# Layer 1 of a two-layer block: gates two units ahead, products of d and of the trace on GpSimd

## The diff under test

Gates are computed two units ahead, with three buffers of `xnT` and `fi` in place of two. GpSimd forms t and d of the next unit, and then takes c2M and c1M of the current one from VectorE; for c1M, ScalarE supplies t-1. D and E, the squares of d, move into `pD` in PSUM. VectorE loses c1M and c2M, and its double-width pM becomes pM2 and pM1; g comes ahead of `apply_f`. ScalarE takes the softplus ahead of the sigmoids, and squares the trace of the next unit at the end of the squares. `a_sum` and `start` now wait for the sigmoids of the unit two ahead.

```diff
-P_STEPS = "fs p nt d".split()
-V_STEPS = "m1 m2 g nT c1M v T2 c1N c2N b4 e4 pN c2M b a pM beta alpha w av n1 n2".split()
+P_STEPS = "fs p nt d c2M c1M".split()
+V_STEPS = "m1 m2 g nT v T2 c1N c2N b4 e4 pN b a pM2 pM1 beta alpha w av n1 n2".split()
 V = {n: i + 1 for i, n in enumerate(V_STEPS)}
 KV = len(V_STEPS)
-A_STEPS = "ev fi0 fi1 sp tt st D E TT sT sq".split()
-A = {n: i + 1 for i, n in enumerate(A_STEPS)}
-KA = len(A_STEPS)
-KP = len(P_STEPS)
+A_STEPS = "ev D E TT sT sq tt st t1 sp fi0 fi1".split()
...
+        NG = 3
+        xnT = [sb(f"xnT{i}", [P, SW, P]) for i in range(NG)]
+        fi = [sb(f"fi{i}", [P, SW, 2 * C]) for i in range(NG)]
...
+        D, E = pD[:, 0, :], pD[:, 1, :]
...
+        a_order, a_at = [], {}
+        for u in range(-2, UNITS):
+            for name in A_STEPS:
+                unit = u + {"ev": 2, "tt": 1, "st": 1, "t1": 1, "sp": 1, "fi0": 2, "fi1": 2}.get(name, 0)
+                if 0 <= unit < UNITS:
+                    a_order.append((name, unit))
+                    a_at[name, unit] = len(a_order)
+
         def an(u, name):
-            return u * KA + A[name] if u >= 0 else 0
+            return a_at[name, u] if u >= 0 else 0
+
+        p_order, p_at = [], {}
+        for u in range(-1, UNITS):
+            for name in P_STEPS:
+                unit = u + (0 if name in ("c1M", "c2M") else 1)
+                if 0 <= unit < UNITS:
+                    p_order.append((name, unit))
+                    p_at[name, unit] = len(p_order)
 
         def pn(u, name):
-            return u * KP + P_STEPS.index(name) + 1
+            return p_at[name, u] if u >= 0 else 0
...
+                pe.wait_ge(a_done, an(u, "ev"))
+                after(pe, v_done, vn(u - 1, "e4"))
...
-                pe.wait_ge(a_done, an(u, "ev"))
-                after(pe, fm_done, u - 1)
-                half(u, 0)
-                delta(u)
-                turn(u)
-                after(pe, out_done, 2 * (u - 1))
-                half(u, 1)
+                def fresh(v, j):
+                    pe.wait_ge(a_done, an(v, "ev"))
+                    if j == 0:
+                        after(pe, fm_done, v - 2)
+                        after(pe, a_done, an(v - 1, "fi0"))
+                    else:
+                        after(pe, out_done, 2 * (v - 2))
+                        after(pe, a_done, an(v - 1, "fi1"))
+                    half(v, j)
+
+                if 0 <= u < UNITS:
+                    delta(u)
+                if u + 1 < UNITS:
+                    fresh(u + 1, 0)
+                if 0 <= u < UNITS:
+                    turn(u)
+                if u + 1 < UNITS:
+                    fresh(u + 1, 1)
...
+                after(pe, a_done, an(min(u + 2, UNITS - 1), "fi0"))
+                if u + 2 >= UNITS:
+                    pe.wait_ge(fm_done, u)
...
+                pe.wait_ge(a_done, an(min(u + 2, UNITS - 1), "fi1"))
+                if u + 2 >= UNITS:
+                    pe.wait_ge(out_done, 2 * u)
...
+            gates(-1)
             gates(0)
             for u in range(UNITS):
-                pe.wait_ge(a_done, an(u, "fi0"))
                 if u:
                     a_sum(u - 1)
                 b_sum(u)
-                pe.wait_ge(a_done, an(u, "fi1"))
                 if u:
                     start(u - 1, 0)
                     start(u - 1, 1)
-                if u:
                     finish(u - 1)
-                if u + 1 < UNITS:
-                    gates(u + 1)
+                gates(u + 1)
...
+            def delta(u):
+                act.wait_ge(pe_d, u + 1)
...
-                act.wait_ge(p_done, pn(u, "nt"))
-                square(tt, nt)
-                square(st, nt, scale=-1.0, bias=s["half"][:, :])
+                act.wait_ge(v_done, vn(u, "g"))
                 act.wait_ge(p_done, pn(u, "d"))
-                square(D, d)
+                square(D, d[u % 2])
...
+            def traces(u):
+                act.wait_ge(p_done, pn(u, "nt"))
+                after(act, v_done, vn(u - 1, "nT"))
+                square(tt, nt[u % 2])
+                after(act, p_done, pn(u - 1, "c2M"))
+                square(st, nt[u % 2], scale=-1.0, bias=s["half"][:, :])
+                after(act, p_done, pn(u - 1, "c1M"))
+                act.activation(t1, nt[u % 2], ACT.Identity, bias=s["minus"][:, :]).then_inc(a_done, 1)
+
             normalise(0)
             gates(0)
+            normalise(1)
+            traces(0)
+            delta(0)
+            gates(1)
             for u in range(UNITS):
+                if u + 2 < UNITS:
+                    normalise(u + 2)
                 squares(u)
                 if u + 1 < UNITS:
-                    normalise(u + 1)
+                    traces(u + 1)
                 if u:
                     take(u - 1)
                 if u + 1 < UNITS:
-                    gates(u + 1)
+                    delta(u + 1)
+                if u + 2 < UNITS:
+                    gates(u + 2)
...
+                v.wait_ge(a_done, an(u, "sp"))
+                step("g", lambda: tts(wc(SP), wc(flat(pD[:, :, :])), i_full, ALU.mult), True)
                 if u:
                     apply_f(u - 1)
-                v.wait_ge(a_done, an(u, "sp"))
-                step("g", lambda: tts(wc(SP), wc(flat(pD[:, :, :])), i_full, ALU.mult), True)
                 if u == 0:
                     wait_tables(v, tab_out)
                 v.wait_ge(a_done, an(u, "tt"))
                 v.wait_ge(p_done, pn(u, "d"))
-                step("nT", lambda: tsc(nT, d, 2.0, tt, ALU.mult, ALU.subtract))
-                step("c1M", lambda: tsc(c1M, nt, -1.0, d, ALU.add, ALU.mult))
+                step("nT", lambda: tsc(nT, d[u % 2], 2.0, tt, ALU.mult, ALU.subtract))
...
-                step("c2M", lambda: tsc(c2M, st, -0.25, d, ALU.add, ALU.subtract))
-                step("b", lambda: tsc(b_, pN2, 1.0, e4, ALU.add, ALU.subtract))
+                step("b", lambda: tsc(b_, pN2, 1.0, e4, ALU.add, ALU.subtract), True)
                 step("a", lambda: tsc(a_, pN1, 1.0, e4, ALU.add, ALU.subtract))
-                step("pM", lambda: tts(two("pM1"), view(b_, [0, 2], [1, HALF]), two("c1M"), ALU.mult))
-                step("beta", lambda: tts(beta, a_, pM2, ALU.add), True)
+                v.wait_ge(p_done, pn(u, "c1M"))
+                step("pM2", lambda: tsc(pM2, c2M, -0.25, b_, ALU.add, ALU.mult))
+                step("pM1", lambda: tts(pM1, b_, c1M, ALU.mult))
+                step("beta", lambda: tts(beta, a_, pM2, ALU.add))
...
+            def ahead(u):
 
                 tables = tab[u // B % 2]
-                fr, fim = fi[u % 2][:, :, 0:CH], fi[u % 2][:, :, CH:C]
-
-                def half(ap):
-                    return ap.rearrange("p (w c) -> p w c", c=CH)
-
+                fr, fim = fi[u % NG][:, :, 0:CH], fi[u % NG][:, :, CH:C]
                 if u % B == 0:
                     g.wait_ge(t_in[u // B % 2], (u // B // 2 + 1) * 16)
-                after(g, v_done, vn(u - 1, "n2"))
                 g.wait_ge(a_done, an(u, "fi1"))
+                after(g, v_done, vn(u - 2, "n2"))
+                after(g, p_done, pn(u - 1, "d"))
                 g.tensor_tensor(half(fs), fr, fim, ALU.add).then_inc(p_done, 1)
                 g.tensor_tensor(half(p), fr, fim, ALU.mult).then_inc(p_done, 1)
                 g.wait_ge(p_done, pn(u, "fs"))
-                g.tensor_tensor(nt, fs, tables[:, 0, :], ALU.mult).then_inc(p_done, 1)
+                g.tensor_tensor(nt[u % 2], fs, tables[:, 0, :], ALU.mult).then_inc(p_done, 1)
+                after(g, v_done, vn(u - 1, "nT"))
                 g.wait_ge(p_done, pn(u, "p"))
-                g.tensor_tensor(d, p, tables[:, 2, :], ALU.mult).then_inc(p_done, 1)
+                g.tensor_tensor(d[u % 2], p, tables[:, 2, :], ALU.mult).then_inc(p_done, 1)
+
+            def own(u):
+                g.wait_ge(a_done, an(u, "st"))
+                after(g, v_done, vn(u - 1, "pM1"))
+                g.tensor_tensor(c2M, st, d[u % 2], ALU.subtract).then_inc(p_done, 1)
+                g.wait_ge(a_done, an(u, "t1"))
+                g.tensor_tensor(c1M, t1, d[u % 2], ALU.mult).then_inc(p_done, 1)
 
             wait_tables(g, tab_out)
+            ahead(0)
             for u in range(UNITS):
-                middle(u)
+                if u + 1 < UNITS:
+                    ahead(u + 1)
+                own(u)
...
```

More of the change, by code:

```diff
@@ L148, in setup @@
         loaded, steps, placed = (ctx.enter_context(nc.semaphore(n)) for n in ("consts_in", "setup_steps", "parts_placed"))
-        STEPS = 15
+        STEPS = 16
         block = ctx.enter_context(nc.Block())
@@ L173, in _ @@
             step(v.memset(s["half"][:, :], 0.5))
+            step(v.memset(s["minus"][:, :], -1.0))
             step(v.memset(s["eps8"][:, :], 1e-8))
@@ L488, in layer0 @@
         tab = [staged_tab(s, i) for i in range(2)]
-        xnT = [sb(f"xnT{i}", [P, SW, P]) for i in range(2)]
-        fi = [sb(f"fi{i}", [P, SW, 2 * C]) for i in range(2)]
+        NG = 3
```

(73 more changed lines are left out.)

## The program it belongs to

```python
# layer 0 (in this title "layer 1", the first of two); Ar, Ai, Br, Bi are spectra of 7x7 kernels
forget_gate = sigmoid(x_ri @ Wf + bf + 2.0)
input_gate = sigmoid(x_ri @ Wi + bi)
delta = softplus(x_ri @ Wd + bd) * 0.1
Bx_r = Br * x_r - Bi_ * x_i
Bx_i = Br * x_i + Bi_ * x_r
inp_r = delta[..., :c] * input_gate[..., :c] * Bx_r
inp_i = delta[..., c:] * input_gate[..., c:] * Bx_i
def step(h_state, _):            # scanned T = 16 times from zero, per pixel and channel
    h_r, h_i = h_state
    Ah_r = Ar * h_r - Ai * h_i
    Ah_i = Ar * h_i + Ai * h_r
    return ((fg_r * Ah_r + inp_r, fg_i * Ah_i + inp_i), None)
x = x + concatenate([h_r, h_i])  # of _gn(x), a group norm
# then a second layer of convolution gates on _gn(x), untouched by the change
```

## The kernel as it stood

| what | before |
|---|---|
| median of 3 runs | 1279.92 us |
| the profiled execution's own time | 1275.29 us |
| its span | 1273.2 us |
| VectorE busy, 200 to 800 us (layer 0) | 583.3 of 600 us |
| TensorE busy, the same stretch | 550.8 of 600 us |
| ScalarE busy, the same stretch | 406.0 of 600 us |
| GpSimd busy, the same stretch | 144.0 of 600 us |
| granted TensorE clock, the same stretch | 1.00 |

### Its profile

How to read it: one execution, slowest core, us unless ns; L and a number is a source line. 1 busy time by engine, 2 the same in 40 slices (tenths; PEclk the granted TensorE clock), 3 DMA queues, 4 the chain that set the end, 5 groups by cost and what they waited for, 6 DMA issues and landing times. The chain is left out here.

```text
span 1273.2 us, 12924 instructions; the slowest of 8 cores (1262.8 to 1273.2 us)
## 1 busy us (share of the span) xinstructions
PE 1040.0 (82%) x4498; PEld 673.0 (53%) x4498; DVE 1009.1 (79%) x1414; ACT 767.1 (60%) x866; POOL 420.5 (33%) x355
## 2 busy tenths in 40 slices
PE   2856048899898989898898989852999999987996
PEld 2846025565555556565555555521454444447886
DVE  1578949999999999999999999952678888753443
ACT  0667836666767767666767667620367766774442
POOL 0155741313132221313131222301344444434775
PEclk9888568999999999999999999985899999997998
DMA  5768790214252052421522324019678877617997
GB/s 162 256 232 308 293 345 19 91 66 128 108 160 108 17 177 107 123 91 71 177 91 92 103 108 129 31 47 202 149 174 193 184 181 171 153 44 179 327 323 230
DMA packets 121071, 195.67 MB, mean 154 GB/s; under 512 B 3844, under 2 KB 96926, under 8 KB 113054
## 3 DMA queue, kind: packets, MB, share of 16 engines
q1 hardware_dynamic: 121006, 194.84, 51.1%
HBM read 122.73 MB, written 72.09 MB: 153 GB/s over the span
## 5 line engine op out<-in xcount | busy, mean ns | idle before, releaser
L999 PE MATMUL pC<-xn,tp 112*128 112x512 f32 x512 | 233.4, 610 | 0.0
L834 POOL TENSOR_TENSOR tmp<-fi 128x512 f32<-128x512 f32 x32 | 40.7, 1271 | 495.4 <-DVE n L812 483.0
L1184 POOL TENSOR_SCALAR xn<-xg,rstd_x,nmr_x 112x1024 f32<-112x1024 f32 (+1 forms) x128 | 105.8, 846 | 198.7 <-PE pC L999 114.2
L999 PEld LDWEIGHTS pC<-xn,tp 112*128 112x128 f32 x512 | 96.3, 194 | 108.8 <-issue 106.0
L622 PE MATMUL pZ<-n,nident 128*128 128x512 f32 x192 | 97.2, 616 | 61.0 <-DVE n L811 61.0
L711 ACT ACTIVATE tmp<-tmp 128x512 f32<-128x512 f32 x128 | 77.2, 626 | 100.3 <-POOL tmp L837 99.3
L593 PE MATMUL pZ<-first,xnT 128*128 128x256 f32 x512 | 133.8, 384 | 0.0
L1153 DVE TENSOR_TENSOR hs<-zt,pC 64x512 f32<-64x512 f32 x128 | 86.8, 678 | 30.1 <-ACT zt L1044 27.5
L691 ACT ACTIVATE fi<-pZ 128x1024 f32<-128x1024 f32 x64 | 65.6, 1024 | 73.7 <-PE pZ L593 73.3
L593 PEld LDWEIGHTS pZ<-first,xnT 128*128 128x128 f32 x512 | 99.2, 194 | 20.0 <-issue 0.6
L1044 ACT ACTIVATE zt<-pC 64x512 f32<-64x512 f32 x128 | 75.8, 593 | 53.2 <-PE pC L999 44.0
(11 more groups left out here) (149 smaller groups left out, 2329.6 us busy)
## 6 DMA issues: line engine op xcount, KB each, us to landing
xg<-x SPq DMA_DIRECT2D x32, 896.0 KB, 8.0
tabs<-tabs SPq DMA_DIRECT2D x8, 2560.0 KB, 12.4
stage<-tabs SPq DMA_DIRECT2D x16, 1280.0 KB, 8.0
stage<-in_x SPq DMA_DIRECT2D x8, 2048.0 KB, 12.2
stage<-in_x SPq DMA_DIRECT2D x16, 1024.0 KB, 9.7
x<-ot SPq DMA_DIRECT2D x8, 2048.0 KB
x1t<-x1n SPq DMA_DIRECT2D x32, 512.0 KB, 10.2
out_y<-x1t SPq DMA_DIRECT2D x32, 512.0 KB, 8.1
```

The lines of the kernel that those rows point to most:

```text
L999: last = pe.matmul(pC[c // 2 % NPS][:, c % 2, :, :], tp[g % NTP][:, cc, dist, :], xn[g % 2][:, cc, :, :, dist:dist + K], start=dist == 0, ...
L1184: p.tensor_scalar(view(dst[:, 0, b, 0, to:to + 1], [K + 1, BLK], [BLK * B * (K + 1), CG], [1, k1 - k0]), src[:, :, b, :, k0:k1], rstd[0:KI ...
```

## A guess before measuring

VectorE was taken to set layer 0's pace, 20.52 us a unit, with TensorE close behind. Gains of 22 us less 10 at the stores and 4 at the start gave 8 us net: 1272 us, range 1257 to 1286.

## Timing with the edit

Faster: a run takes 0.52% less time than it did.

The kernel takes 1275.03 us, median of all 6 runs, against 1279.77 us before, also 6. The other four lie between 1272.11 and 1276.56 us, with a median of 1273.1 us; one further run on record took 1269.13 us. Ratio to before 0.9948, 95% interval 0.9922 to 0.9973: a small gain, about 6.7 us.

A forecast was written before the change was run, and what follows sets the result against it.

The forecast's parts named there:

- VectorE gets rid of 1.6 us a unit: Layer 0 units: about 1.6 us a unit saved, only 0.7 us stays, as b_sum releases v; about 22 us over 31 units.
- Once per row the store of `ot` delays the sigmoids: At each row's store: `take` waits up to 1.9 us, a_sum starts some 1.5 us late, seven times, 10 us lost.
- The slack ahead of a_sum: Before a_sum, which waits for ScalarE's sigmoids: only some 0.6 us of slack estimated.
- The step had the store's wait grow: At `take`, once per row: a shorter unit lengthens the wait for the store of ot by about as much.
- The first unit loses about 4 us: First unit: trace squares, softplus and next gates come before the squares of d; about 4 us lost.
- The feared other side: Every unit: late sigmoid holds a_sum by 1.2 us, the unit gains nothing, about 1290 us; chance of slower 0.18.

## Review

### Why the prediction was right on the whole, and which terms were off

The forecast was 1272 us (1257 to 1286), made of 22 us gained in ordinary units, 10 lost once per row and 4 at the start. Measured: a gain of 6.7 us, ratio 0.9948 (0.9922 to 0.9973). The range was wide against the gain (it holds the 1280 us of no change), so the landing inside it says less than the terms do. In what follows v and n1 are products on VectorE, v once a unit and n1 near its end; a_sum and b_sum are the two sums that TensorE makes between n1 and the next v. T2, c1N, c1M, c2M, alpha and w are further products of a unit. Intervals are from v to v.

- "VectorE gets rid of 1.6 us a unit, but only 0.7 counts, since TensorE's two sums between n1 and v set that stretch": held. The unit went from 20.54 to 19.78 us, 0.77 less or 23.8 us over 31 intervals (0.55 of it between v and n1, the rest between n1 and v), and VectorE waits 0.83 us for the sums ahead of v. With c1M put back on VectorE the ordinary unit stayed at 19.78 us and the wait fell to 0.23; with c2M back as well the unit rose to 20.31, and the kernel took 1279.75 us, ratio 0.9998: no gain at all. The main cause of the gain is therefore c2M moved to GpSimd, 0.53 us a unit; moving c1M, and t-1 to ScalarE for it, brought nothing that could be measured (1271.4 us without it, 1273.1 with it).
- "Once per row the store of `ot` delays the sigmoids, and a_sum with them, by 1.5 us, seven times: 10 us": the chain is right. With two buffers for `ot` the kernel took 1264.95 us, ratio 0.988 against 0.9948, 8 us less. Not all of the excess was the store's: with the two buffers core 3 still lost 3.7 us, 2.5 of them in an interval where GpSimd waited for the load of the tables and ScalarE for GpSimd. The slack ahead of a_sum, estimated at 0.6 us, measured 0.69. The size of the term came out by luck, as errors in it cancelled. Six stores delayed a_sum and not seven, as the six waits in the row before the change already said, and the start was late by 1.2 to 1.3 us a store on cores 3 and 6 and by 0.8 over all eight cores, not by 1.5. The step had the store's wait grow because the unit became shorter; over all eight cores it grew from 1.25 us on average to 1.40 only. Against that, TensorE's clock was left out: in one interval on core 6 a_sum was 1.6 us late, TensorE had stood idle 2.28 us, and its next 3.5 us were granted 0.51 of the clock, which took another 1.7 us, 3.3 together. The longest interval of any core was 3.6 us too long, others less than 0.1, and a core lost 1.6 to 13.0 us in all.
- "The first unit loses about 4 us": mis-sized. It was 5.4 on core 3: 1.8 to the first v and 3.6 from there to the second. Of the 3.6, T2 waited 2.25 for ScalarE's squares, which stand behind two table loads, the softplus, the next unit's sigmoids and one more normalise; nearly all of the rest are two VectorE operations slowed beside GpSimd (1.28 us).
- The last interval was left out of the sum: that is the step that failed. It took 3.75 to 5.1 us more than an ordinary one. With no further unit to prepare, GpSimd forms c2M and c1M at once, beside alpha and w on VectorE, and TensorE has no gates to compute, stands idle 7.16 us and comes back at the lower clock (0.52). A timeline of core 3 shows both; L891 is c2M, L893 c1M, L853 alpha, L854 w and L652 a_sum:

```profile
812.37 1.58 POOL L891 TENSOR_TENSOR tmp<-tmp 128x512 f32<-128x512 f32 x1 [5.02 <-DVE tmp L851]
812.75 1.75 DVE L853 TENSOR_TENSOR tmp<-tmp 128x512 f32<-128x512 f32 x1
...
813.91 1.70 POOL L893 TENSOR_TENSOR tmp<-tmp 128x512 f32<-128x512 f32 x1
814.42 2.28 DVE L854 TENSOR_TENSOR ld<-tmp,vv 128x1024 f32<-128x1024 f32 x1
...
819.11 3.57 PE L652 MATMUL pZ<-n,nident 128*128 128x512 f32 x4 [7.16 <-DVE n L857]
```

  L853 and L854 cost 1.07 us more each than in other units (by the starts behind them), and a_sum's first passes 1.62 us more (3.41 and not 1.79): 3.76 in all, which is the excess.
- The feared other side, a late sigmoid that costs 1.2 us in every unit, did not come about: only at the stores did TensorE wait for it (11.8 us in six waits on core 6). Its price was also added up wrong. 1.2 us lost against 0.7 gained is 0.5 lost a unit, 15.5 over 31, and with 4 at the start that makes some 1299 us and not 1290.
- The prediction gave D and E in PSUM no part at all. That they lie there is worth more than the whole gain: with both put back in SBUF, the kernel took 1314.1 us, 2.7% more than before the change. T2 and c1N, beside c2M and c1M on GpSimd, then took 1.17 and 1.75 us and not 0.69 and 0.68, and the unit 1.58 us more, all of it there.

On core 3 it adds up: 23.8 gained, 9.7 lost per row, 5.4 at the start, 3.75 at the end, 4.9 us left of layer 0. The rest of that core's program, which the change does not touch, differed between the two executions by more than this (by 6.4 us behind the last v), so a single span says little here; the timed runs decide.

### What to carry to other kernels

Before counting what an offload takes off the busiest engine, follow which stretches between two of its operations are closed by another engine: work removed there turns into a wait. When work is done further ahead, ask what it now stands behind (here one store's wait behind a copy, behind two table loads) and look at the first and last units, where the overlap is another one. An operand in PSUM can be what makes an offload to GpSimd affordable.

### What the runs showed of the hardware

- VectorE operations whose operands all lie in SBUF were held up beside a GpSimd operation that reads SBUF: 0.68 us became 1.17 (T2), 1.75 (alpha, c1N) and 1.76 (c1M), and GpSimd's 1.27 became 1.72 (c1M, beside T2 and c1N). With one operand in PSUM the same pairs, T2 and c1N beside c2M and c1M, took 0.69 and 0.68 us beside 1.27 and 1.28. The Trainium skill, "SBUF — State Buffer", section "SBUF: two separate sides", describes a port pair that a VectorE instruction with two SBUF inputs and a GpSimd instruction that reads SBUF hold in turn, each for its whole length. With D and E in SBUF, T2, which ended 0.55 us after c2M (528.98 and 528.43), and c1N, which ended 0.54 us after c1M (530.66 and 530.12), agree with it.
- In one interval on core 6 TensorE stood idle 2.28 us, and its granted clock was 0.51 over the next 3.5 us, so that a start 1.6 us late on the path cost 3.3. The length of the wait alone does not tell when this happens: it followed seven of the 48 waits at the stores, one of only 1.88 us, while after three of 2.29 us the same four passes took 1.82 us at a granted clock of 1.00. After the 0.71 us that every ordinary unit has they took 1.79 us, and after the 1.75 us of the kernel before as well.
